# A graph-attention and expert kernel on one core: a separate slot order for the first five slots, eight x buffers, and weights on a second queue

## The diff under test

Six things are changed together.

1. The first five slots (`FILL`) have an order of their own, `slot_fill`, on TensorE, ScalarE and VectorE. VectorE normalizes first in a slot and takes the statistics of the next group last; ScalarE copies `fT` and `pT` ahead of `relu`; TensorE does `t_hout` ahead of `t_g`. The setup of the weights on VectorE is cut in three parts, the last behind the first `d_norm`.
2. `xb` has eight buffers for four, and SP issues the load of x three slots ahead.
3. ScalarE's queue issues the six small loads for the graph layer; TensorE's first transposes wait for two of them, for six before.
4. Constants come in two parts: five GpSimd steps first, the rest (`late_consts`) in slot 1.
5. ScalarE runs one small Exp at the start (`warm`).
6. The expert weights are issued in slot 5, for slot 3 before.

```diff
+XRING = 8
+AHEAD = 3
+    FILL = 5
-        xb = sb("xb", [P, RING, TPG, C])
+        xb = sb("xb", [P, XRING, TPG, C])
...
+            def load_x(t):
+                g = back(t, -AHEAD, NG)
+                if g is None:
+                    return
+                after(sp, S["elu_pos"], g, XRING)
+                sp.dma_start(xb[:, g.x], x_g[g.n]).then_inc(x_in[g.x], 16)
             def load(t):
+                load_x(t)
...
                 sp.dma_start(adjb[:, g.two], adj_g[g.n]).then_inc(adj_in[g.two], 16)
-                if g.n > 0:
-                    load_weights(g.n)
+                if g.n == 1:
+                    load_weights()
+                if g.n == 5:
+                    load_experts()
...
+            for n in range(AHEAD):
+                load_x(Group(n - AHEAD))
...
                 minus_one(t)
+                if t.n == 1:
+                    late_consts()
...
             pe.wait_ge(ident_ok, 2)
-            pe.wait_ge(gat_loaded, 16 * 6)
+            pe.wait_ge(ga_loaded, 16 * 2)
...
-            pe.wait_ge(consts, 22)
+            pe.wait_ge(consts, 5)
             pe.wait_ge(setup_dve, 2)
+            pe.wait_ge(gat_loaded, 16 * 4)
...
+            def slot_fill(t):          # TensorE
+                t_f2(t)
+                t_lg(t)
+                t_fT(t)
+                t_pT(t)
+                t_hout(t)
+                t_g(t)
...
-            act.wait_ge(setup_dve, 7)
+            for dst, src in ((w_sb[:], g_w), (a12_sb[:], g_a12)):
+                act.dma_start(dst, src).then_inc(ga_loaded, 16)
+            for dst, src in ((a_sb[:, 0:1], g_a1), (a_sb[:, 1:2], g_a2), (w2v[:, 0:C], g_w2),
+                             (bg[0:1, :], f_bg.rearrange("(o e) -> o e", o=1))):
+                act.dma_start(dst, src, allow_slow_non_contiguous=True).then_inc(gat_loaded, 16)
+            act.wait_ge(consts, 5)
+            nc.scalar.activation(warm[:], half[:], ACT.Exp).then_inc(act_warm, 1)
...
+            def slot_fill(t):          # ScalarE
+                a_expm(t)
+                a_exp(t)
+                a_fT(t)
+                a_pT(t)
+                a_relu(t)
+                a_gT(t)
...
+            def slot_fill(t):          # VectorE
+                if t.n == 0:
                     d_stats(t)
                     d_aggr(t)
-                    if t.n == 0:
-                        weights()
-                    if t.n == 2:
-                        split_w1()
+                    weights(0)
+                    d_stats(Group(1))
+                    d_aggr(Group(1))
+                    weights(1)
+                if t.n == 1:
+                    d_norm(t)
+                    weights(2)
+                    d_mask(t)
+                    d_stats(Group(2))
+                    d_aggr(Group(2))
+                if t.n >= 2:
+                    d_norm(t)
+                    d_v(t)
+                    d_mask(t)
+                    d_elu(t)
+                    d_x2(t)
+                    d_stats2(t)
+                    d_aggr2(t)
+                    d_probs(t)
+                    d_probs_n(t)
+                    d_f2(t)
+                    d_leaky(t)
+                    d_max(t)
+                    d_stats(Group(t.n + 1))
+                    d_aggr(Group(t.n + 1))
+                if t.n == 2:
+                    split_w1()
```

More of the change, by code:

```diff
@@ L28, in __init__ @@
     def __init__(self, n):
-        self.n, self.ring, self.two = n, n % RING, n % 2
+        self.n, self.ring, self.two, self.x = n, n % RING, n % 2, n % XRING
 def back(t, by, n_groups):
@@ L100, in build @@
         half = sb("half", [P, TPG])
+        warm = sb("warm", [P, TPG])
         first = sb("first", [P, NE])
@@ L203, in bank @@
             return ps[:, b, :].rearrange("p (t c) -> p t c", t=TPG)
-        gat_loaded, w_loaded, bd_loaded, wd_loaded = (sem(n) for n in ("gat_loaded", "w_loaded", "bd_loaded", "wd_loaded"))
+        ga_loaded, gat_loaded, w_loaded, bd_loaded, wd_loaded = (sem(n) for n in (
+            "ga_loaded", "gat_loaded", "w_loaded", "bd_loaded", "wd_loaded"))
         w1_parts = sem("w1_parts")
         ident_ok = sem("ident_ok")
-        consts = sem("consts")
+        consts, late, act_warm = sem("consts"), sem("late"), sem("act_warm")
         setup_pe, setup_dve = sem("setup_pe"), sem("setup_dve")
-        x_in = [sem(f"x_in{i}") for i in range(RING)]
+        x_in = [sem(f"x_in{i}") for i in range(XRING)]
         adj_in = [sem(f"adj_in{i}") for i in range(2)]
@@ L307, in _, with load_weights, load_experts @@
         def _(sp):
[L308 to L323, removed]
+            def load_weights():
+                sp.wait_ge(consts, 5)
+                for dst, src in ((w1g[:], g_w1), (w1f[:], f_w1), (b1f[:], f_b1.rearrange("(h p) -> p h", p=P)),
+                                 (wg[:, :, 0:NE], f_wg.rearrange("(h p) e -> p h e", p=P))):
+                    sp.dma_start(dst, src, allow_slow_non_contiguous=True).then_inc(w_loaded, 16)
+            def load_experts():
+                sp.dma_start(bd[:], f_bd.rearrange("(o e) c -> o (e c)", o=1).to_broadcast([P, NE * C])
+                             ).then_inc(bd_loaded, 16)
+                sp.dma_start(wd[:].rearrange("p (e h c) -> p e h c", e=NE, h=NCH),
+                             f_wd.rearrange("e (h p) c -> p e h c", p=P)).then_inc(wd_loaded, 16)
+            def load_x(t):
[4 more added lines that the diff above has]
+                sp.dma_start(xb[:, g.x], x_g[g.n]).then_inc(x_in[g.x], 16)
             def load(t):
+                load_x(t)
                 g = back(t, 0, NG)
@@ L372, in _ @@
                                     pattern=[[-1, P]], channel_multiplier=1).then_inc(ident_ok, 1)
-            nc.gpsimd.memset(before[:], 0.0).then_inc(consts, 1)
-            nc.gpsimd.memset(ones_bf[:], 1.0).then_inc(consts, 1)
+            nc.gpsimd.memset(half[:], -0.5).then_inc(consts, 1)
+            nc.gpsimd.memset(ones_row[:], 1.0).then_inc(consts, 1)
             nc.gpsimd.memset(far[:], 0.0).then_inc(consts, 1)
-            nc.gpsimd.memset(ones_row[:], 1.0).then_inc(consts, 1)
-            nc.gpsimd.memset(half[:], -0.5).then_inc(consts, 1)
@@ L378, in _ @@
[L378 to L383, removed]
@@ L384, in _ @@
             nc.gpsimd.memset(wg[:], 0.0).then_inc(consts, 1)
-            nc.gpsimd.memset(hot[:], 0.0).then_inc(consts, 1)
-            pool.wait_ge(consts, 13)
+            pool.wait_ge(consts, 4)
             nc.gpsimd.affine_select(out=far[:], in_=far[:], compare_op=ALU.not_equal, fill=NEG / SLOPE, base=0,
                                     pattern=[[-1, P]], channel_multiplier=1).then_inc(consts, 1)
-            nc.gpsimd.affine_select(out=before[:], in_=before[:], compare_op=ALU.is_ge, fill=1.0, base=0,
-                                    pattern=[[-1, P]], channel_multiplier=1).then_inc(consts, 1)
@@ L392, in _ @@
[L392 to L403, removed]
+            pool.wait_ge(consts, 5)
+            def late_consts():
+                nc.gpsimd.memset(before[:], 0.0).then_inc(late, 1)
+                nc.gpsimd.memset(ones_bf[:], 1.0).then_inc(late, 1)
+                nc.gpsimd.memset(upto[:], 1.0).then_inc(late, 1)
+                nc.gpsimd.memset(padrow[:], 0.0).then_inc(late, 1)
+                nc.gpsimd.iota(first_i[:], pattern=[[-1, NE]], base=NE, channel_multiplier=0).then_inc(late, 1)
+                nc.gpsimd.iota(carry_i[:], pattern=[[REGION, NE]], base=0, channel_multiplier=0).then_inc(late, 1)
+                nc.gpsimd.iota(part_i[:], pattern=[[0, 1]], base=0, channel_multiplier=1).then_inc(late, 1)
+                nc.gpsimd.iota(tok_i[:], pattern=[[P, TPG]], base=0, channel_multiplier=1).then_inc(late, 1)
+                nc.gpsimd.memset(hot[:], 0.0).then_inc(late, 1)
+                pool.wait_ge(late, 9)
+                nc.gpsimd.affine_select(out=before[:], in_=before[:], compare_op=ALU.is_ge, fill=1.0, base=0,
+                                        pattern=[[-1, P]], channel_multiplier=1).then_inc(late, 1)
+                nc.gpsimd.affine_select(out=upto[:], in_=upto[:], compare_op=ALU.is_ge, fill=0.0, base=0,
+                                        pattern=[[1, NE], [-1, NE]], channel_multiplier=0).then_inc(late, 1)
+                nc.gpsimd.iota(padrow[:, TOKEN:TOKEN + 1].bitcast(I32), pattern=[[0, 1]], base=TOKENS,
+                               channel_multiplier=0).then_inc(late, 1)
+                nc.gpsimd.tensor_copy(first[:], first_i[:]).then_inc(late, 1)
+                nc.gpsimd.tensor_copy(carry[:], carry_i[:]).then_inc(late, 1)
+                nc.gpsimd.tensor_copy(region0[:], carry_i[:]).then_inc(late, 1)
+                nc.gpsimd.tensor_copy(part_f[:], part_i[:]).then_inc(late, 1)
+                nc.gpsimd.tensor_copy(tok[:], tok_i[:]).then_inc(late, 1)
+                pool.wait_ge(late, 17)
+                pool.dma_start(rows[NE * REGION:NE * REGION + P, :], padrow[:]).then_inc(pad0_sent, 16)
@@ L419, in minus_one @@
```

(56 more changed lines are left out.)

## The computation

```python
x = x + gnn(layernorm(x), adj)          # gnn: h = f W; logits = a_1, a_2 and a_12 terms
x = x + experts(layernorm(x))

# gnn (f = layernorm(x)):
logits = (h @ a_1)^T + h @ a_2 + (h @ a_12) @ h^T
att = softmax(where(adj > 0, leaky_relu(logits, 0.2), -9e15))
out = elu(f @ W_1 + (att @ f) @ W_2)

# experts (8 of them, hidden size 512):
H = gelu(xf @ W1 + b1); probs = softmax(H @ Wg + bg); e = argmax(probs)
out = probs[e] * (H @ Wd[e] + bd[e])
```

## The kernel as it stood

| | before |
|---|---|
| median of 3 runs | 668.69 us |
| the profiled execution, its own time | 669.68 us |
| its span in the profile | 667.9 us |
| TensorE busy (PE) | 604.0 us, 90% |
| VectorE busy (DVE) | 509.0 us, 76% |
| ScalarE busy (ACT) | 463.9 us, 69% |
| GpSimd busy (POOL) | 401.1 us, 60% |
| mean granted TensorE clock | 0.981 |

### Its profile

One profiled execution on the slowest core, in us unless ns is written; L12 is line 12 of the kernel. 1 busy time (PEld: TensorE's weight loads), 2 busy tenths in 40 slices (PEclk: granted clock), 3 DMA queues, 4 the chain that ended last, 5 costly groups with the idle time before them and its releaser, 6 DMA issues. The chain is left out here.

```text
span 667.9 us, 16009 instructions
## 1 busy us (share of the span) xinstructions
PE 604.0 (90%) x4174; PEld 497.0 (74%) x4174; DVE 509.0 (76%) x2154; ACT 463.9 (69%) x974; POOL 401.1 (60%) x551
## 2 busy tenths in 40 slices
PE   3889999999999999888999999988888999999990
PEld 2667777777777777676878888776677898999880
DVE  4589999999999999988888887765465556565540
ACT  1569999999999998787888777865643545444430
POOL 5123776767677676565476666666654565656563
PEclk9989999999999999989999999998899999999996
DMA  5441212222131212142222211121223232322210
GB/s 147 126 112 33 89 57 85 62 62 83 50 93 54 88 57 78 46 120 66 73 77 74 76 42 43 49 61 54 69 65 87 71 84 68 85 75 78 80 36 11
DMA packets 66346, 47.84 MB, mean 72 GB/s; under 512 B 9144, under 2 KB 60856, under 8 KB 66259
## 3 DMA queue, kind: packets, MB, share of 16 engines
q1 hardware_dynamic: 57778, 29.69, 17.1%
q0 software_dynamic: 8480, 17.13, 7.7%
HBM read 29.13 MB, written 18.17 MB: 71 GB/s over the span
## 5 line engine op out<-in xcount | busy, mean ns | idle before, releaser
L443 POOL DMA_INDIRECT rows<-rowb,desti x128 | 139.3, 1089 | 122.9 <-DVE desti L1192 93.7
L459 POOL DMA_INDIRECT out<-cout,ctok x136 | 134.4, 988 | 45.3 <-issue 45.3
L902 ACT ACTIVATE chT<-ps,b1f 128x512 f32<-128x512 f32 x136 | 91.2, 689 | 78.8 <-PE ps L592 77.8
L737 PE MATMUL ps<-wd,chT 128*128 x1088 | 129.0, 278 | 0.9 <-ACT chT L902 0.9
L737 PEld LDWEIGHTS ps<-wd,chT 128*128 128x128 f32 x1088 | 125.6, 194 | 2.9 <-issue 2.7
L875 ACT ACTIVATE hT<-ps,b1f 128x512 f32<-128x512 f32 x128 | 81.4, 691 | 0.4
L1326 DVE SCALAR_TENSOR_TENSOR cout<-ps,crow 128x128 f32<-128x128 f32 x136 | 38.3, 345 | 34.8 <-PE ps L737 34.8
L590 PE MATMUL ps<-cx_hi,w_hi 128*128 128x512 f32 x136 | 57.3, 421 | 0.3 <-ACT chT L902 0.3
L590 PE MATMUL ps<-xT_hi,w_hi 128*128 128x512 f32 x128 | 56.7, 443 | 1.1 <-ACT hT L875 0.8
L591 PE MATMUL ps<-cx_hi,w_lo 128*128 128x512 f32 x136 | 54.4, 400 | 0.0
L592 PE MATMUL ps<-cx_lo,w_hi 128*128 128x512 f32 x136 | 54.2, 398 | 0.0
(11 more groups left out here) (170 smaller groups left out, 1465.2 us busy)
## 6 DMA issues: line engine op xcount, KB each, us to landing
crow<-rows SPq DMA_DIRECT2D x136, 66.0 KB
xb<-x SPq DMA_DIRECT2D x32, 256.0 KB, 2.9
adjb<-adj SPq DMA_DIRECT2D x32, 256.0 KB, 3.3
out<-cout,ctok POOLq DMA_INDIRECT x136
rows<-rowb,desti POOLq DMA_INDIRECT x128
rows<-padrow SPq DMA_DIRECT2D x8, 66.0 KB, 1.6
bd<-L_ffn_bd SPq DMA_DIRECT2D x1, 512.0 KB, 5.5
w1f<-L_ffn_W SPq DMA_DIRECT2D x1, 256.0 KB, 3.7
```

Source lines behind the costliest of these rows:

```text
L443: nc.gpsimd.indirect_dma_start(rows[:, :], bass.IndirectOffsetOnAxis(desti[:, g.ring, b:b + 1], 0), rowb[:, g.ring, b, :], None, bounds_ch ...
L459: nc.gpsimd.indirect_dma_start(out_rows[:, :], bass.IndirectOffsetOnAxis(ctok[:, q.ring, b:b + 1], 0), cout[:, q.ring, b, :], None, bounds ...
L737: m = nc.tensor.matmul(bank(y_bank(q.n))[:, b, :], chT[:, q.two, h, b * P:(b + 1) * P], wd[:, bass.ds(experts[b] * (NCH * C) + h * C, C)], ...
L902: nc.scalar.activation(chT[:, q.two, h, :], ps[:, hid_bank(q.n, h), :], ACT.Gelu, bias=b1f[:, h:h + 1]).then_inc(C_["hid"], 1)
```

## Timing with the edit

The edit cost 0.91% of the run time.

The changed kernel takes 674.65 us (median of 4 runs, 673.98 to 675.49), the kernel before 668.57 us beside it: a ratio of 1.0091, 95% interval 1.0073 to 1.0108. It is slower by 6.1 us; the forecast was 665.1 us.

What follows compares the result with a forecast made beforehand. It took the first 43 us to be bound by the chain of one group through three engines, none full. 4.5 - 2.5 + 0.9 + 0.5 + 0.2 = 3.6 us gained gave 665.1 us, between 662.2 and 667.7 us.

Steps and rivals of the forecast that it cites:

- A lead in the fill shifts everything behind it and reaches the end: From slot 5 at 42.73 us TensorE, VectorE and ScalarE are nearly full, so a lead gained earlier should reach the end.
- fn of group 0 (its normalized x) at 7.9 us: At the front, VectorE would write fn at about 7.9 us instead of 11.18 us, 3.3 us earlier.
- The table load of 1.28 us off the path: Moved ahead of the first transposes; with the earlier fn, the first g product leads by 4.5 us.
- The new orders cost 2.5 us: In the fill, later relu, g, elu and next normalization were allowed to cost 2.5 us of the 4.5 us lead.
- The strongest way to slower: Slots 3 and 4 serialized, TensorE idle, its clock lowered once more, the whole lead lost: 670.5 us; slower had 0.05.
- The wait of 0.88 us for x and the statistics out of slot 5: Gains from VectorE's wait for x and 0.87 us of statistics leaving its full slot 5, counted as 0.9 and 0.5 us.
- The later wait for x of 2.1 us: Only a tenth of this wait was counted as gain, 0.2 us, as other engines cover it.

## Review

### Why the forecast was wrong

The main cause: the new orders of the first five slots, VectorE's and ScalarE's above all, leave TensorE waiting in slots 3 and 4, its clock falls to 1.2 GHz twice, and the fill ends later. With the old orders of slots 2 to 4 put back on all three engines, and every other part of the change kept, the kernel ran at 0.9959 of the kernel before (interval 0.9941 to 0.9977) instead of 1.0091 (1.0073 to 1.0108): the orders cost some 8.8 us, the rest of the change gains 2.7 us.

- **A lead in the fill shifts everything behind it and reaches the end.** Right in direction. The changed kernel is 4.12 us behind when the first group reaches the gate's transposes and their cast, and 4.31 us behind at the last group of stage 1. On the way the lag grows to 6.02 us and comes back; the forecast had no such thing.
- **fn of group 0 (its normalized x) at 7.9 us, from two loads to wait for and a setup in three parts.** Wrong by 2.2 us: it started at 10.14 us. The first transposes needed two loads, but the next products needed the other four, and VectorE's second setup part, which stands ahead of the first normalization, waits for those products. The last small load was issued at 3.19 us on ScalarE's queue and released TensorE at 8.19 us. Before, it was issued at 3.75 us on the one queue and landed by 5.39 us. Four loads of x of 256 KB each were issued on the other queue from 0.81 us on, and one of adjacency, as large, at 2.95 us. While the small load was under way, from 3 to 8 us, the 16 DMA engines were busy at a share of 0.90; in the kernel before, from 3 to 5.5 us, at 0.40. The Trainium skill says in "DMA: Bandwidth & Descriptors", section "Issuing engines are not separate DMA queues", that DMAs started from different engines run on the same 16 DMA engines and interleave. The trace fits that, with 5.0 us from issue to release instead of 1.6 us; no run took the loads of x away, so that they were what held the small load back is not shown.
- **The table load of 1.28 us off the path.** Right: it was over at 5.04 us, and the copy of fT followed the transposes at once. With fn this gave a lead of 2.4 us at the first g product (fT times the combined weights), where 4.5 us were forecast.
- **The new orders cost 2.5 us.** This is the step that failed. The waits that the forecast named are there (relu behind the copies, the split of W1 ahead of the normalization, the elu behind v), but the sum is 8.8 us. Put back alone, VectorE's order gave 5.7 us (ratio 1.0006), and the other two together 3.1 us more. With VectorE's and TensorE's old and ScalarE's new, the ratio was 1.0027, so that ScalarE's order is worth 4.5 us there. Each ratio is uncertain by about 0.2%, and what one order is worth depends on the other two, so that 5.7 and 4.5 do not add up to 8.8. TensorE's order put back alone (g ahead of hout, the product that ends the graph layer) moved the ratio to 1.0066, and the interval, 1.0045 to 1.0086, overlaps that of the changed kernel. The statistics of the next group stayed at a slot's end in all of these runs; what they cost there is not known.
- **What the sum left out: the clock.** It priced a lowered clock only in its way to slower. TensorE had two gaps, 2.34 and 2.19 us, each followed by some 6.8 us at 1.2 GHz; before there was one such stretch, with 0.58 and 0.73 granted over two times 2.5 us. Short filler matmuls put into the two gaps, with all orders new, kept the granted clock at 2.4 GHz in the traced execution and brought the ratio to 1.0037: 3.6 of the 6.1 us lost, uncertain by some 1.7 us. What is left goes with VectorE's waits: there xn, the second normalization, begins 4.0 us after its reciprocal deviation is ready, with all old orders 0.6 us after. That these waits are all of it was not tested.
- **The strongest way to slower** named this: slots 3 and 4 serialized, TensorE idle, its clock lowered once more, 670.5 us. It was given a chance of 0.05. Its mechanism came about, with two falls and 674.65 us, but it laid the cause on hout ahead of g, and TensorE's order was the one whose effect the runs could not tell from none.
- **The wait of 0.88 us for x and the statistics out of slot 5, counted as 0.9 and 0.5.** VectorE has no wait for x there any more. The statistics of group 5 are out of slot 5, but they stand at the end of slot 4, ahead of xn of group 0 (42.62 and 43.81 us), just where the kernel before had those of group 4 (39.15 and 41.26 us). No run shows what either was worth.
- **The later wait for x of 2.1 us, counted as 0.2.** It is gone, VectorE waits for x only at the start (4.2 us). It bought nothing visible: in the same stretch something else slowed down.

That last is a second effect. In 100 to 250 us GpSimd's small step ahead of the second reciprocal deviation takes 562 ns for 253, and VectorE waits for its result. The lines of GpSimd and the waits of VectorE there, before and then after:

```profile
L410 POOL TENSOR_SCALAR ve<-rowb 128x4 f32<-128x4 f32 x13 | 3.3, 253 | 1.0
```

```profile
DVE xn L1110 <- POOL rowb L412: 0.5, 1, 0.5
```

```profile
L421 POOL TENSOR_SCALAR ve<-rowb 128x4 f32<-128x4 f32 x13 | 7.3, 562 | 0.9
```

```profile
DVE xn L1159 <- POOL rowb L423: 4.7, 10, 0.6
```

The kernel with all old orders put back shows it too (633 ns, 5.8 us of waits), so that it does not come from the orders. The traces show what goes with it: VectorE's cast of the mask, which begins at almost the same time. Timelines before, then after:

```profile
166.10 0.22 POOL L410 TENSOR_SCALAR ve<-rowb 128x4 f32<-128x4 f32 x1
166.18 0.43 DVE L1038 TENSOR_SCALAR maskb<-adjb 128x512 bf16<-128x512 int32 x1
```

```profile
170.84 0.68 POOL L421 TENSOR_SCALAR ve<-rowb 128x4 f32<-128x4 f32 x1
170.88 0.42 DVE L1087 TENSOR_SCALAR maskb<-adjb 128x512 bf16<-128x512 int32 x1
```

The eight traces (before, after and six variants) have 101 such steps between 100 and 250 us. Where the mask began at most 0.05 us behind the step, 70 of 71 steps took 0.56 us or more; where it began 0.07 us or more behind, 10 of 11 took 0.22 us. In the kernel before 1 of 13 steps was slow, in each of the others 10 to 13. No run moved the mask away from the step, and why the two lie closer together in all the changed kernels stays open.

### What to carry to other kernels

In the fill of a pipeline, price a new order by the chain of one group through the engines, instruction by instruction, and then by how long TensorE stands: two waits of 2.3 and 2.2 us there were followed by work at 1.2 GHz, and about 3.6 us came back when the waits were filled. When several orders change at once, each engine's order must be judged with the others', since one engine's late step (relu, 2.2 us later) becomes the next one's idle time. Look, too, at what small loads that are needed first share the DMA engines with: here the last of them took 5.0 us instead of 1.6 us while bulk loads of another queue were under way.

### What the runs showed of the hardware

- The granted clock fell behind gaps of TensorE of 2.34 and 2.19 us, but it also fell, with VectorE's and TensorE's old orders and ScalarE's new one, behind shorter ones of 1.00, 0.74, 0.15 and 0.77 us between 22 and 27.4 us. It did not fall in the kernel with all old orders, whose gaps from 19.7 to 27.2 us were 1.27, 0.32, 0.15 and 1.02 us. What tells these two apart was not settled: neither the longest gap nor their sum does. Even the same gaps can end differently: 1.08 and 1.02 us ahead of the transposed probabilities and of g in slot 4 were followed by a fall in the kernel before (0.58 from 37.5 to 40 us), and by none with all old orders (1.00).
- The stretch of 22.5 to 25 us in the changed kernel has a granted clock of 1.00 although TensorE waits from 23.9 us on; the fall shows only from 25 us on. A gap and the slow work that follows it stand in different stretches.
- A filler of TensorE, a float32 product of 128 by 128, is two records of together 0.23 us at the full clock. 18 of them took 4.18 us in a gap of 2.3 us, and fillers of that length brought the ratio to 1.0057; fillers that fitted the gaps brought it to 1.0037 (the intervals overlap), and the first cast of xT came 2.7 us earlier with them.
- A GpSimd step on 128x4 float32 took 0.22 us, or 0.56 to 0.76 us when VectorE's cast of a 128x512 int32 mask to bf16 began within 0.05 us of it (70 of 71 cases).
